# Two layers of graph messages on one core: table rows picked by the low bits of the source, and products summed with the input innermost

## The chip, the cores and the metric

One core of one Trainium2 chip runs the kernel. The metric is the device time of one execution in microseconds; the time before the change is 4211.98 us, the median of three runs (4211.09 to 4219.41).

## What is computed

A graph of 12,500 nodes with 32 features and 212,500 directed edges (src, dst), sorted by dst. Each layer normalises the nodes, makes one message an edge out of the source's row, and sums the messages at the destination:

```
h = relu(layernorm(x))
# layer 0
msgs = (h * rsqrt(deg_out))[src]
x = x + relu((segment_sum(msgs, dst) * rsqrt(deg_in)) @ W + b)
h = relu(layernorm(x));  s = h[:, :8];  v = h[:, 8:].reshape(n, 8, 3)
# layer 1, an edge: w = (relu(edge_feat @ W1 + b1) @ W2 + b2).reshape(4, 8, 8)
m0 = a * (einsum('ei,eio->eo', s[src] * sh0, w_000) + c * einsum('eim,em,eio->eo', v[src], sh1, w_110))
m1 = a * (einsum('ei,em,eio->eom', s[src], sh1, w_011) + einsum('eim,eio->eom', v[src] * sh0, w_101))
x = x + segment_sum([m0, m1], dst) + [s @ si_w0, v @ si_w1]
```

In each einsum i runs over 8 inputs, o over 8 outputs. Every edge has weights of its own, so the products with w are elementwise work and not one product of matrices.

## The kernel before

The text calls the reference's layer 0 "layer 1" and its layer 1 "layer 2", as the code's semaphores do. Edges are padded to 208 chunks of 1024, each 8 tiles of 128 edges. A tile has one edge a partition. Four chunks make one iteration of a loop, each with a slot j of its own in a ring of four (`RING`).

**Gathers.** GpSimd fetches the source rows of a tile with one indirect DMA (L431, `g<-table,idx`): 128 rows of 128 B from a table in device memory, by indices that SP's queue loaded ahead (L338, L349, L406). GpSimd does nothing else. A slot is refilled when the chunk four earlier has been used: in layer 1 by the one-hot counter (`onehot1_ready`), in layer 2 by `d_ready`, which L1136 raises.

**Layer 1.** At the start 32 chunks are gathered from x itself (`x_rows`, 256 gathers) while VectorE and TensorE count the degrees; they are kept in `acc_b`. Then the normalised table, `table1`, is stored, and gathers come from it. For 64 chunks (`beside_early`) two of the kept chunks are worked in beside every four new ones. The last 112 chunks (`alone`) gather only 7 of their 8 tiles. The eighth is *made*: the whole table lies on chip, split into three bf16 parts (`split`, L1108 to L1111), node groups on the partitions. VectorE compares the key of each of the tile's 128 sources with the partition's key (`make_source`: L955 cuts the key out of the source, L959 compares, two key groups an operation), TensorE multiplies that selector with the three parts of each group (`source_rows`, L641), and VectorE keeps the node that the rest of the source names (`choose`: L968 masks, L974 sums). Before the change the key is `source >> 4` in seven groups of 128 keys, and a key has 16 neighbouring nodes, 512 columns: 7 x 3 products of 512 columns a chunk. `whole` is loaded by SP (L372, L374) behind the store of `table1`, ahead of the index loads of L349. The row is ready before TensorE's window sums (L607) of that chunk and VectorE's add (L918).

**Layer 2.** For each chunk TensorE computes the hidden layer (L714) and the 256 weights of each edge (L726) in two halves of four tiles, into PSUM. ScalarE scales the gathered rows into `q` (`coefs`: eight L558, one L559) once all eight gathers of the chunk have landed. VectorE then runs, in this order, one chunk after the other:

- `d_coefs(c)`: the one-hot L906 of the chunk; then, when ScalarE's `q` is there, `vsh` (L1132) and its sum over three components (L1136);
- `products(c, 0)`: L1147 and L1152 multiply three groups and one group of 64 weights by `q` into `prod_b`; L1158 multiplies two groups into `prod_a`, whose sums TensorE makes; L1163 sums `prod_b` over the inputs;
- `products(c, 1)`, the same for the other half;
- `join_sums(c - 1)`: two adds L918 of the sums of the chunk before; `finish_messages(c)`: L1172, which lets TensorE sum the chunk (`messages_ready`) and SP load its next `sh` (L409);
- where a block of 512 nodes is complete, copies L1215 and L1216 and later L1221 for its output; 25 blocks in all.

Then the one-hot of chunk c + 1 follows. `prod_b` holds each group as (input, output) with the output innermost:

```
                dve.tensor_reduce(
                    msg_b[:, b, 4 * h:4 * h + 4, 0:32].rearrange("p t (g o) -> p t g o", o=MUL),
                    prod_b[:, h, :, :, :].rearrange("p t g (i o) -> p t g o i", o=MUL),
                    AX, ALU.add).then_inc(reduced, 1)
```

so that L1163 reads the eight terms of one sum 8 words apart.

Of the kernel before, what the change touches and what calls it, by code (L numbers as in the profile page):

```python
# [26 lines left out]
ALU = mybir.AluOpType  # L27
# [6 lines left out]
P = 128  # L34
# [8 lines left out]
TILES = 8  # L43
# [25 lines left out]
GROUP = 16  # L69
GROUP_LOG = GROUP.bit_length() - 1  # L70
GROUPS = -(-NODES // (P * GROUP))
# [4 lines left out]
def gnn_program(nc, x_rows, src_all, src_chunks, src_rows, dst_all, dst_chunks, edge_t, sh_chunks,  # L76
                w_l0, b_l0, w1, b1, w2, skip_w, sel_a, sel_b, ident_in, out):
    assert EARLY % RING == 0 and REG_ITERS > A_ITERS + 1
    assert BLOCKS % TABLE_PARTS == 0
    assert CHUNKS % (2 * HB // TILES) == 0 and CHUNKS % 2 == 0  # L80
    with ExitStack() as ctx:
# [69 lines left out]
        flat_b = prod_b[:, :, :, :, :].rearrange("p h t g k -> p (h t g k)")  # L151
# [26 lines left out]
        flat_q = q[:, :, :, :].rearrange("p b t k -> p (b t k)")  # L178
# [135 lines left out]
        def _(sp):  # L314
# [52 lines left out]
            for k in range(2):  # L367
# [104 lines left out]
        def _(act):  # L472
# [105 lines left out]
        def _(pe):  # L578
# [54 lines left out]
            def source_rows(m, b):  # L633
# [5 lines left out]
                for k in range(GROUPS):  # L639
                    for n in range(3):  # L640
                        mm = pe.matmul(ps[:, R_BANK + b, :], source[:, b, k, :], split[n][:, k, :],  # L641
# [129 lines left out]
        def _(dve):  # L771
# [55 lines left out]
            for iota, m in ((iota_p, P), (iota_r, NR)):  # L827
# [14 lines left out]
                                   GROUP - 1, None, ALU.bitwise_and))  # L842
# [34 lines left out]
            dve.memset(whole[:, GROUPS - 1, :], 0.0).then_inc(whole_clear, 1)  # L877
# [71 lines left out]
            def make_source(m, j, b, load):  # L949
# [5 lines left out]
                dve.tensor_scalar(key, keys[:, j, :], GROUP_LOG, None, ALU.logical_shift_right).then_inc(key_ready, 1)  # L955
# [7 lines left out]
            def choose(m, c, j, b):  # L963

                if isinstance(m, int) and m >= M_ALL:
# [5 lines left out]
                    in1=ps[:, R_BANK + b, :].rearrange("p (b f) -> p b f", f=FEAT),  # L971
# [135 lines left out]
            dve.wait_ge(whole_in, 32)  # L1107
# [18 lines left out]
            def d_coefs(i, j):  # L1126
# [9 lines left out]
                dve.tensor_reduce(q[:, b, :, 0:MUL], vsh[:, :, :, :], AX, ALU.add).then_inc(d_ready, 1)  # L1136
# [3 lines left out]
            def products(c, j, h):  # L1140
# [4 lines left out]
                qt = q[:, b, 4 * h:4 * h + 4, :]  # L1145
# [6 lines left out]
                dve.tensor_tensor(  # L1152
                    prod_b[:, h, :, 3, :].rearrange("p t (i o) -> p t i o", o=MUL),
                    w[:, :, 192:256].rearrange("p t (i o) -> p t i o", o=MUL),
                    qt[:, :, 40:48, None].to_broadcast([P, 4, MUL, MUL]), ALU.mult).then_inc(prodb_ready, 1)
                if h == 0:
                    dve.wait_ge(d_ready, c + 1)
                dve.tensor_tensor(  # L1158
                    prod_a[:, b, 4 * h:4 * h + 4, :].rearrange("p t (k o) -> p t k o", o=MUL),
                    w[:, :, 0:128].rearrange("p t (k o) -> p t k o", o=MUL),  # L1160
# [141 lines left out]
```

## Time and profile before

| what | value |
|---|---|
| median of 3 runs | 4211.98 us |
| the profiled execution | 4211.46 us, span 4209.6 us |
| TensorE: matmul busy, weight loads busy | 3353.3 us (80%), 2290.1 us (54%) |
| VectorE busy | 3165.8 us (75%) |
| ScalarE busy | 747.8 us (18%) |
| GpSimd busy | 3168.0 us (75%) |
| mean granted TensorE clock | 0.853 of full |
| layer 1 from the kept rows / from the table / with made rows / layer 2 | until 334 / 1016 / 2024 / 4209.6 us |

A busy share counts the time in which an engine runs an instruction; the time that GpSimd takes from the end of one gather to the start of the next isn't in it. The shares are means over stages that differ: in layer 2 TensorE and VectorE are each busy nine tenths of the time, in the first part of layer 1 four to five tenths.

### The profile page before, as it was taken

The page shows a single profiled execution, that of the slowest core. Times are in us where ns is not written, and L with a number is a line of the kernel's source. Part 1 is how long each engine was busy: PE and PEld are TensorE (multiplying, and loading weights), DVE is VectorE, ACT ScalarE, POOL GpSimd, SP SyncE. Part 2 cuts the span into 40 slices and gives each one's busy share as a digit, 9 for nine tenths or more (in the row PEclk, how much of TensorE's full clock was granted, in tenths as well). Part 3 has the DMA queues.
Part 4 walks back from the last instruction along what each step waited for, and adds up shares of the span by engine and source line. Part 5 has one row for each costly group of instructions (what it writes and reads, how often), then busy time and mean ns, then how long its engine had stood idle before and what let it go on. Part 6 is the DMA issues. An engine that isn't in the chain of part 4 may idle for free.

```text
span 4209.6 us, 73975 instructions
## 1 busy us (share of the span) xinstructions
PE 3353.3 (80%) x19374; PEld 2290.1 (54%) x19375; DVE 3165.8 (75%) x6094; ACT 747.8 (18%) x2428; POOL 3168.0 (75%) x3222
## 2 busy tenths in 40 slices
PE   4653444444788888777799999999999999999998
PEld 3543444443444444433466666666666666666666
DVE  9994444444666666555599898989999999998998
ACT  0000000001000000000333332333333333333332
POOL 7777777777777777777677777777777777777775
PEclk9998555555888888888899998999989999999998
DMA  2012111111111111111111111111111111111111
GB/s 54 14 34 51 38 38 38 38 38 27 21 23 22 22 23 23 22 22 22 24 30 28 28 29 28 28 28 29 28 28 29 29 28 28 30 28 28 28 29 18
DMA packets 237528, 120.99 MB, mean 29 GB/s; under 512 B 148944, under 2 KB 224785, under 8 KB 237393
## 3 DMA queue, kind: packets, MB, share of 16 engines
q0 software_dynamic: 102912, 52.90, 8.8%
q1 hardware_dynamic: 123241, 48.20, 5.1%
q10 hardware_dynamic: 11344, 19.53, 1.4%
q8 instruction: 12, 0.20, 0.0%
q14 instruction: 19, 0.16, 0.0%
HBM read 115.44 MB, written 4.92 MB: 29 GB/s over the span
## 4 chain that ended last, share of the span: by engine, by line
POOL 66%; issue 25%; DVE 3%; PE 2%; DVEq 1%; DMA 1%; ACT 1%; POOLq 1%; SPq 0%; ACTq 0%
POOL g L431 66%; PE ps L641 1%; PE ps L607 1%; DMA g<-table,idx 1%; ACT acc_b L537 0%; PE ps L673 0%; DVE prod_a L959 0%; DVE prod_a L968 0%; DMA idx<-src_chunks 0%; DVEq L923 0%; DVEq L922 0%; DVE prod_b L1147 0%; POOLq L429 0%; ACT q L558 0%; DVE onehot L906 0%
## 5 line engine op out<-in xcount | busy, mean ns | idle before, releaser
L431 POOL DMA_INDIRECT g<-table,idx x2960 | 2913.8, 984 | 932.4 <-issue 895.0
L726 PE MATMUL ps<-w_s,hid 128*128 128x256 f32 x3328 | 899.5, 417 | 1.9 <-DVE prod_a L1158 1.6
L726 PEld LDWEIGHTS ps<-w_s,hid 128*128 128x128 f32 x3328 | 643.0, 203 | 452.1 <-issue 366.6
L1163 DVE TENSOR_REDUCE msg_b<-prod_b 128x128 f32<-128x1024 f32 x416 | 828.3, 1991 | 0.0
L641 PE MATMUL ps<-split_s,prod_a 128*128 128x512 bf16 x1568 | 537.2, 428 | 70.0 <-DVE prod_a L959 69.5
L918 DVE TENSOR_TENSOR acc_a<-acc_a,ps 33x68 f32 (+1 forms) x416 | 90.2, 217 | 529.5 <-PE ps L607 438.0
L546 ACT ACTIVATE hid<-ps,b_s 64x512 f32<-64x512 f32 x416 | 282.4, 679 | 1157.2 <-PE ps L714 1155.1
L714 PE MATMUL ps<-ef,w_s 32*64 32x512 f32 x832 | 480.7, 659 | 6.5 <-issue 6.4
L607 PE MATMUL ps<-onehot,g 128*33 128x68 f32 x2816 | 269.0, 267 | 266.0 <-issue 168.0
L607 PE MATMUL ps<-onehot,prod_a 128*128 128x68 f32 x3328 | 410.3, 277 | 78.0 <-issue 69.8
L607 PEld LDWEIGHTS ps<-onehot,prod_a 128*128 128x128 f32 x3328 | 401.6, 194 | 123.9 <-issue 116.5
L558 ACT ACTIVATE q<-g,sh 128x32 f32<-128x32 f32 x1664 | 374.5, 309 | 291.5 <-DMA g<-table,idx 287.7
L607 PEld LDWEIGHTS ps<-onehot,g 128*33 128x33 f32 x2816 | 233.2, 139 | 331.5 <-issue 303.4
L1147 DVE TENSOR_TENSOR prod_b<-ps,q 128x768 f32<-128x768 f32 x416 | 394.6, 949 | 17.8 <-PE ps L726 17.8
L906 DVE TENSOR_TENSOR onehot<-iota_all,dst_rel 128x544 f32<-128x544 f32 x416 | 299.7, 721 | 61.0 <-issue 52.8
L641 PE MATMUL ps<-xc,prod_a 128*128 128x512 bf16 x784 | 331.3, 423 | 0.0
L641 PEld LDWEIGHTS ps<-split_s,prod_a 128*128 128x128 bf16 x1568 | 159.0, 107 | 285.5 <-issue 98.8
L431 POOL DMA_INDIRECT g<-x_rows,idx x256 | 253.7, 991 | 80.1 <-issue 77.5
L1158 DVE TENSOR_TENSOR prod_a<-ps,q 128x512 f32<-128x512 f32 x416 | 283.4, 681 | 0.0
L590 PE MATMUL ps<-acc_b 128*128 128x100 bf16 x1664 | 172.5, 273 | 123.1 <-DVE acc_b L855 123.1
L607 PE MATMUL ps<-onehot,msg_b 128*56 128x68 f32 x3328 | 248.3, 230 | 0.0
L590 PEld LDWEIGHTS ps<-acc_b 128*128 128x128 bf16 x1664 | 148.5, 126 | 147.1 <-DVE acc_b L855 147.1
(127 smaller groups left out, 2759.0 us busy)
## 6 DMA issues: line engine op xcount, KB each, us to landing
g<-table,idx POOLq DMA_INDIRECT x2960
ef<-edge_t SPq DMA_DIRECT2D x208, 128.0 KB
ef<-src_rows ACTq DMA_DIRECT2D x31, 512.0 KB
prod_b<-src_rows SPq DMA_DIRECT2D x112, 64.0 KB, 2.9
idx<-src_chunks SPq DMA_DIRECT2D x416, 4.0 KB
g<-x_rows,idx POOLq DMA_INDIRECT x256
sh<-sh_chunks SPq DMA_DIRECT2D x208, 16.0 KB
table<-hn ACTq DMA_DIRECT2D x5, 320.0 KB, 3.6
```

Of the source, the lines that this page charges most:

```text
L431: pool.indirect_dma_start(out=g[:, j, t, 0:FEAT], out_offset=None, in_=table, in_offset=bass.IndirectOffsetOnAxis(ap=idx[:, j, t:t + 1], a ...
L546: act.activation(hid[0:HID, h, :], ps[0:HID, H_BANK + h, :], ACT.Relu, bias=b1_s[:, 0:1]).then_inc(hidden_ready, 1)
L558: act.activation(q[:, j % 2, t, 8:40], g[:, j, t, 0:FEAT], ACT.Copy, scale=sh[:, j, t, 0:1])
L590: mm = pe.matmul(deg, oh_p[:, b, t // QUAD, :, t % QUAD], oh_r[:, b, t // QUAD, :, t % QUAD], start=False, stop=False, skip_group_check=True)
L607: mm = pe.matmul(ps[0:m, S_BANK + b, col:col + WIN], r, oh(t), start=(t == 0), stop=(t == TILES - 1))
L641: mm = pe.matmul(ps[:, R_BANK + b, :], source[:, b, k, :], split[n][:, k, :], start=(k == 0 and n == 0), stop=(k == GROUPS - 1 and n == 2))
L714: pe.matmul(ps[0:HID, H_BANK + h, :], w1_s[32 * j:32 * j + 32, :], ef[32 * j:32 * j + 32, 512 * h:512 * h + 512], start=True, stop=True, t ...
L726: mm = pe.matmul(w_ps[h][:, t, :], hid[:, h, P * t:P * t + P], w2_s[:, :], start=True, stop=True)
L906: dve.tensor_tensor(onehot[:, b, :, :], iota_all[:, None, 0:WIN].to_broadcast([P, TILES, WIN]), dst_rel[:, bass.ds(c * TILES, TILES)][:, : ...
L1147: dve.tensor_tensor(prod_b[:, h, :, 0:3, :].rearrange("p t m (i o) -> p t m i o", o=MUL), w[:, :, 128:192].rearrange("p t (i o) -> p t i o ...
L1158: dve.tensor_tensor(prod_a[:, b, 4 * h:4 * h + 4, :].rearrange("p t (k o) -> p t k o", o=MUL), w[:, :, 0:128].rearrange("p t (k o) -> p t ...
L1163: dve.tensor_reduce(msg_b[:, b, 4 * h:4 * h + 4, 0:32].rearrange("p t (g o) -> p t g o", o=MUL), prod_b[:, h, :, :, :].rearrange("p t g (i ...
```

## The change

Two edits.

*Made rows.* The key of a source is its lower ten bits, in eight groups of 128 keys; the nodes of a key are 1024 apart, 13 at most. So the parts have 8 x 416 columns for 7 x 512, TensorE makes 8 x 3 products of 416 columns, `choose` compares `source >> 10` with 13 places, and the fourth L959 covers two groups where it covered one. `whole` is loaded by nine DMAs, whose rows are 128 B apart from their neighbours, where there were two with runs of 2 KB.

*Layer 2's sums.* `prod_b` holds each group as (output, input), the input innermost; the two weight groups that go there are transposed on the host, and `q` is laid out as [half, group, tile, input]. L1147, L1152 and L1158 multiply the same elements in another order. L1163 reads neighbours.

```diff
-GROUP = 16
-GROUP_LOG = GROUP.bit_length() - 1
-GROUPS = -(-NODES // (P * GROUP))
+GROUPS = 8
+KEYS = GROUPS * P
+KEY_LOG = KEYS.bit_length() - 1
+GROUP = -(-NODES // KEYS)
+FULL, LAST = NODES // KEYS, NODES % KEYS // P
+WHOLE_LOADS = GROUPS + 1
...
-        q = sb("q", [P, 2, TILES, 48])
+        q = sb("q", [P, 2, 2, 6, 4, MUL])
...
-        prod_b = sb("prod_b", [P, 2, 4, 4, 64])
+        prod_b = sb("prod_b", [P, 2, 4, 4, MUL, MUL])
...
-            full = GROUPS - 1
-            sp.dma_start(whole[:, 0:full, :], table1[0:full * P * GROUP, :].rearrange(
-                "(k p b) f -> p k (b f)", p=P, b=GROUP)).then_inc(whole_in, 16)
-            sp.dma_start(whole[0:(NODES - full * P * GROUP) // GROUP, full, :], table1[full * P * GROUP:, :].rearrange(
-                "(p b) f -> p (b f)", b=GROUP)).then_inc(whole_in, 16)
+            by_key = table1[0:FULL * KEYS, :].rearrange("(b k p) f -> k p b f", k=GROUPS, p=P)
+            for k in range(GROUPS):
+                sp.dma_start(whole[:, k, 0:FULL * FEAT].rearrange("p (b f) -> p b f", f=FEAT),
+                             by_key[k]).then_inc(whole_in, 16)
+            sp.dma_start(whole[:, 0:LAST, FULL * FEAT:], table1[FULL * KEYS:, :].rearrange(
+                "(k p) f -> p k f", p=P)).then_inc(whole_in, 16)
...
-                    act.activation(q[:, j % 2, t, 8:40], g[:, j, t, 0:FEAT], ACT.Copy, scale=sh[:, j, t, 0:1])
-                act.activation(q[:, j % 2, :, 40:48], g[:, j, :, 0:MUL], ACT.Copy).then_inc(coefs_ready, 1)
+                    act.activation(q[:, j % 2, t // 4, 1:5, t % 4, :],
+                                   g[:, j, t, 0:FEAT].rearrange("p (g i) -> p g i", i=MUL), ACT.Copy,
+                                   scale=sh[:, j, t, 0:1])
+                act.activation(q[:, j % 2, :, 5, :, :],
+                               g[:, j, :, 0:MUL].rearrange("p (h t) i -> p h t i", h=2), ACT.Copy).then_inc(coefs_ready, 1)
...
-                                   GROUP - 1, None, ALU.bitwise_and))
+                                   KEY_LOG, None, ALU.logical_shift_right))
...
-            dve.memset(whole[:, GROUPS - 1, :], 0.0).then_inc(whole_clear, 1)
+            dve.memset(whole[:, LAST:, FULL * FEAT:], 0.0).then_inc(whole_clear, 1)
...
-                dve.tensor_scalar(key, keys[:, j, :], GROUP_LOG, None, ALU.logical_shift_right).then_inc(key_ready, 1)
+                dve.tensor_scalar(key, keys[:, j, :], KEYS - 1, None, ALU.bitwise_and).then_inc(key_ready, 1)
...
                 dve.tensor_tensor(
-                    prod_b[:, h, :, 0:3, :].rearrange("p t m (i o) -> p t m i o", o=MUL),
-                    w[:, :, 128:192].rearrange("p t (i o) -> p t i o", o=MUL)[:, :, None, :, :].to_broadcast([P, 4, 3, MUL, MUL]),
-                    qt[:, :, 16:40].rearrange("p t (m i) -> p t m i", m=3)[:, :, :, :, None].to_broadcast([P, 4, 3, MUL, MUL]),
-                    ALU.mult)
+                    here[:, 0:3, :, :, :].rearrange("p m t o i -> p m t (o i)"),
+                    w[:, None, :, 128:192].to_broadcast([P, 3, 4, MUL * MUL]),
+                    qt[:, 2:5, :, None, :].to_broadcast([P, 3, 4, MUL, MUL]), ALU.mult)
...
                 dve.tensor_reduce(
-                    msg_b[:, b, 4 * h:4 * h + 4, 0:32].rearrange("p t (g o) -> p t g o", o=MUL),
-                    prod_b[:, h, :, :, :].rearrange("p t g (i o) -> p t g o i", o=MUL),
-                    AX, ALU.add).then_inc(reduced, 1)
+                    msg_b[:, b, 4 * h:4 * h + 4, 0:32].rearrange("p t (g o) -> p g t o", o=MUL),
+                    here, AX, ALU.add).then_inc(reduced, 1)
```

## Rows read from the trace of the kernel before

**Rows 1.** The page's chain that ended last: shares of the span by engine.
```profile
POOL 66%; issue 25%; DVE 3%; PE 2%; DVEq 1%; DMA 1%; ACT 1%; POOLq 1%; SPq 0%; ACTq 0%
```

**Rows 2.** GpSimd's waits: us, times, longest; the span, then 980 to 1080 us.
```profile
POOL g L431 <- issue: 972.4, 3189, 0.3
POOL g L431 <- DMA table<-hn: 18.9, 1, 18.9
...
POOL g L431 <- DVE onehot L906: 11.8, 2, 8.2
```

**Rows 3.** Gathers: ns min/median/max, 335 to 1016 us; busy and mean, made rows, layer 2.
```profile
L431 POOL DMA_INDIRECT g<-table,idx x522: 943/947/2258, 335.2 to 1014.8; - x174
...
L431 POOL DMA_INDIRECT g<-table,idx x756 | 735.8, 973 | 241.7 <-issue 224.7 <-DVE onehot L906 17.0
...
L431 POOL DMA_INDIRECT g<-table,idx x1620 | 1587.0, 980 | 494.0 <-issue 493.4 <-DMA idx<-src_chunks 0.3 <-DVE q L1136 0.3
```

**Rows 4.** Timeline, GpSimd and VectorE, near 2983 us: start us, us.
```profile
2983.36 2.01 POOL L431 DMA_INDIRECT g<-table,idx  x1 [0.30 <-issue]
...
2983.22 0.41 DVE L1216 COPY hn<-acc_b 96x512 f32 x1
2983.55 0.71 DVE L906 TENSOR_TENSOR onehot<-iota_all,dst_rel 128x544 f32<-128x544 f32 x1
2984.19 0.38 DVE L1132 TENSOR_TENSOR vsh<-g,sh 128x192 f32<-128x192 f32 x1
```

**Rows 5.** Timeline, GpSimd and VectorE, an ordinary chunk of layer 2.
```profile
2953.29 0.95 POOL L431 DMA_INDIRECT g<-table,idx  x1 [0.31 <-issue]
...
2960.79 0.94 POOL L431 DMA_INDIRECT g<-table,idx  x1 [0.30 <-issue]
...
2963.29 0.99 POOL L431 DMA_INDIRECT g<-table,idx  x1 [0.30 <-issue]
...
2954.08 0.39 DVE L1132 TENSOR_TENSOR vsh<-g,sh 128x192 f32<-128x192 f32 x1 [0.68 <-ACT q L559]
...
2962.46 0.34 DVE L1172 TENSOR_TENSOR msg_b<-msg_b,sh 128x192 f32<-128x192 f32 x1
2962.73 0.73 DVE L906 TENSOR_TENSOR onehot<-iota_all,dst_rel 128x544 f32<-128x544 f32 x1
2964.11 0.39 DVE L1132 TENSOR_TENSOR vsh<-g,sh 128x192 f32<-128x192 f32 x1 [0.65 <-ACT q L559]
```

**Rows 6.** VectorE's groups by form over the span: busy us, mean ns, idle before.
```profile
L1163 DVE TENSOR_REDUCE msg_b<-prod_b 128x128 f32<-128x1024 f32 x416 | 828.3, 1991 | 0.0
...
L1147 DVE TENSOR_TENSOR prod_b<-ps,q 128x768 f32<-128x768 f32 x416 | 394.6, 949 | 17.8 <-PE ps L726 17.8
...
L959 DVE TENSOR_TENSOR prod_a<-prod_a,first 128x256 bf16<-128x256 int32 x336 | 122.9, 421 | 3.8
L968 DVE SCALAR_TENSOR_TENSOR prod_a<-iota_all,low,ps 128x512 f32<-128x512 f32 x112 | 119.8, 1070 | 72.5 <-PE ps L641 72.4
...
L974 DVE TENSOR_REDUCE g<-prod_a 128x32 f32<-128x512 f32 x112 | 76.8, 686 | 3.8
```

**Rows 7.** Timeline of VectorE after the last gather.
```profile
4188.63 1.99 DVE L1163 TENSOR_REDUCE msg_b<-prod_b 128x128 f32<-128x1024 f32 x1
```

**Rows 8.** The chain that ended last, where the made rows begin: start us, us.
```profile
1018.02 3.90 DVE acc_b L1109
...
1029.52 6.53 PE ps L641 x21
```

**Rows 9.** DMA: issue of the table load; its KB and us to landing; two queues.
```profile
342.93 0.38 SPq L372 DMA_DIRECT2D acc_b<-table  x1
...
acc_b<-table SPq DMA_DIRECT2D x1, 1536.0 KB, 8.4
...
q0 software_dynamic: 102912, 52.90, 8.8%
q1 hardware_dynamic: 123241, 48.20, 5.1%
```

More of the change, by code:

```diff
@@ L78, in gnn_program @@
     assert EARLY % RING == 0 and REG_ITERS > A_ITERS + 1
-    assert BLOCKS % TABLE_PARTS == 0
+    assert BLOCKS % TABLE_PARTS == 0 and NODES == FULL * KEYS + LAST * P and GROUP == FULL + 1
     assert CHUNKS % (2 * HB // TILES) == 0 and CHUNKS % 2 == 0
@@ L149, in gnn_program @@
         dst_i, src_i, src_p, src_b, src_r = (acc_a[:, k * T_ALL:(k + 1) * T_ALL].bitcast(I32) for k in range(5))
-        flat_b = prod_b[:, :, :, :, :].rearrange("p h t g k -> p (h t g k)")
+        flat_b = prod_b[:, :, :, :, :, :].rearrange("p h g t o i -> p (h g t o i)")
         dst_c = flat_b[0:CHUNKS // 2, 0:2 * CHUNK].bitcast(I32).rearrange("q (s e) -> q s e", s=2)
@@ L177, in gnn_program @@
         low_i = acc_a[:, 5 * T_ALL:5 * T_ALL + CHUNKS].bitcast(I32)
-        flat_q = q[:, :, :, :].rearrange("p b t k -> p (b t k)")
+        flat_q = q[:, :, :, :, :, :].rearrange("p b h g t i -> p (b h g t i)")
         early_g = flat_q[:, 0:TILES * (FEAT + 1)].rearrange("p (t f) -> p t f", f=FEAT + 1)
@@ L640, in source_rows @@
                     for n in range(3):
-                        mm = pe.matmul(ps[:, R_BANK + b, :], source[:, b, k, :], split[n][:, k, :],
+                        mm = pe.matmul(ps[:, R_BANK + b, 0:GROUP * FEAT], source[:, b, k, :], split[n][:, k, :],
                                        start=(k == 0 and n == 0), stop=(k == GROUPS - 1 and n == 2))
@@ L970, in choose @@
                     in0=iota_all[:, 0:GROUP, None].to_broadcast([P, GROUP, FEAT]), scalar=low[:, bass.ds(c, 1)],
-                    in1=ps[:, R_BANK + b, :].rearrange("p (b f) -> p b f", f=FEAT),
+                    in1=ps[:, R_BANK + b, 0:GROUP * FEAT].rearrange("p (b f) -> p b f", f=FEAT),
                     op0=ALU.is_equal, op1=ALU.mult).then_inc(chosen_ready, 1)
@@ L1106, in _ @@
             dve.wait_ge(table1_out, 16 * TABLE_PARTS)
-            dve.wait_ge(whole_in, 32)
+            dve.wait_ge(whole_in, 16 * WHOLE_LOADS)
             link(dve.tensor_copy(split[0], whole))
@@ L1135, in d_coefs @@
                 dve.wait_ge(vsh_ready, c + 1)
-                dve.tensor_reduce(q[:, b, :, 0:MUL], vsh[:, :, :, :], AX, ALU.add).then_inc(d_ready, 1)
+                dve.tensor_reduce(q[:, b, :, 0, :, :], vsh[:, :, :, :].rearrange("p (h t) i m -> p h t i m", h=2),
+                                  AX, ALU.add).then_inc(d_ready, 1)
             onehot2_ready = sem("onehot2_ready")
@@ L1144, in products @@
                 w = w_ps[h]
-                qt = q[:, b, 4 * h:4 * h + 4, :]
+                qt = q[:, b, h, :, :, :]
+                here = prod_b[:, h, :, :, :, :]
                 dve.wait_ge(weights_ready, k + 1)
                 dve.tensor_tensor(
-                    prod_b[:, h, :, 0:3, :].rearrange("p t m (i o) -> p t m i o", o=MUL),
-                    w[:, :, 128:192].rearrange("p t (i o) -> p t i o", o=MUL)[:, :, None, :, :].to_broadcast([P, 4, 3, MUL, MUL]),
-                    qt[:, :, 16:40].rearrange("p t (m i) -> p t m i", m=3)[:, :, :, :, None].to_broadcast([P, 4, 3, MUL, MUL]),
-                    ALU.mult)
+                    here[:, 0:3, :, :, :].rearrange("p m t o i -> p m t (o i)"),
+                    w[:, None, :, 128:192].to_broadcast([P, 3, 4, MUL * MUL]),
+                    qt[:, 2:5, :, None, :].to_broadcast([P, 3, 4, MUL, MUL]), ALU.mult)
                 dve.tensor_tensor(
-                    prod_b[:, h, :, 3, :].rearrange("p t (i o) -> p t i o", o=MUL),
-                    w[:, :, 192:256].rearrange("p t (i o) -> p t i o", o=MUL),
-                    qt[:, :, 40:48, None].to_broadcast([P, 4, MUL, MUL]), ALU.mult).then_inc(prodb_ready, 1)
+                    here[:, 3, :, :, :],
+                    w[:, :, 192:256].rearrange("p t (o i) -> p t o i", i=MUL),
+                    qt[:, 5, :, None, :].to_broadcast([P, 4, MUL, MUL]), ALU.mult).then_inc(prodb_ready, 1)
                 if h == 0:
@@ L1269 @@
     w2 = np.concatenate([w2[:, 3 * mm:], w2[:, :mm], w2[:, 2 * mm:3 * mm], w2[:, mm:2 * mm]], axis=1)
+    w2 = np.concatenate([w2[:, :2 * mm], w2[:, 2 * mm:].reshape(HID + 1, 2, MUL, MUL).transpose(0, 1, 3, 2).reshape(
+        HID + 1, 2 * mm)], axis=1)
     skip = np.zeros((FEAT, FEAT), np.float32)
```

6 lines of the change are left out of this document (3 added, 3 removed).

## The prediction

> **What bounds the kernel now.** I read the page first. No engine is full, but the chain that ended last is GpSimd's gathers and the time between them, 66% and 25% [rows 1]. GpSimd's waits say what "between" is [rows 2]: 972 us over 3189 gaps that wait for nothing, 0.305 us each, and under 40 us of real waits, 18.9 of them for the table at the change of layers and 11.8 where the made rows begin. So the program is a string of 3216 gathers. The free pace of one is 0.947 + 0.305 = 1.252 us [rows 3], eight a chunk are 10.02 us, and neither VectorE nor TensorE appears in the string. What they do counts only where it lengthens a gather, starves it at a boundary, or stands in the tail.
>
> The gathers are not all at the free pace. In layer 2 the mean is 980 ns against a median of 947 [rows 3]: 33 ns on each of 1664 gathers, 55 us in all, or 0.264 us a chunk. Where this comes from is seen in two places. The gather at 2983.36 took 2.01 us: under it VectorE ran a copy, the one-hot L906 and L1132 back to back until 2984.57, and the gather ended 0.80 us after that [rows 4]. A free gather lasts 0.95, so it asks for something about 0.13 us after its start, is held until VectorE's train of such operations ends, and then does its other 0.8 us. The gather at 2963.29 agrees: L906 ended 0.17 us after its start and it took 0.99, held by 0.04 [rows 5]. The gather at 2960.79 lay under the reduction L1163 (VectorE's work between L1132 and L1172) and took 0.94: a reduction holds nothing, and the mean over layer 2 leaves no room for the multiplies to hold any. The Trainium skill, SBUF — State Buffer, section SBUF: two separate sides, says that VectorE and GpSimd share one pair of SBUF ports as an exclusive lock, so that GpSimd cannot write descriptors while VectorE holds it; these rows agree.
>
> The pair L1172, L906 is the longest such train in an ordinary chunk: 2962.46 to 2963.46, 1.00 us [rows 5], against 1.25 us between gathers. It fits between two askings with 0.25 us to spare, and in this chunk it does. A chunk that is not late is locked to the gathers: last gather, landing, ScalarE's q, L1132 (it waits for ScalarE [rows 5]), the products, L1172, L906. So the pair sits at one fixed place against the gathers, chunk after chunk.
>
> **The change, part by part.**
>
> *Sum over the inputs, layer 2.* The reduction L1163 reads its eight terms 32 bytes apart now and takes 1991 ns for 1024 elements; L974 reads neighbours and takes 686 for 512 [rows 6]. An operation of this engine costs some 150 ns and then a price an element; L974's is (686-150)/512 = 1.047 ns, so 1024 neighbours cost about 1.22 us, 0.77 less. Bounds: 1.99, nothing saved, and 1.07, no start at all; I take 1.22, as L974 is the same operation. Over 416 reductions VectorE gets 320 us back. Elements, operands and engines of the multiplies stay; L1147 (949 ns) and the others keep their price, bounded by one more start, 0.15 us, in either direction. ScalarE's eight scalings write runs of 8 instead of 32; same count, taken at the same price.
>
> What the 320 us buy: nothing directly, since VectorE waits for ScalarE already [rows 5] and GpSimd waits for neither. But both reductions of a chunk lie between L1132 and L1172, so the pair moves 1.54 us earlier against L1132, and L1132 is tied to the gathers. In the chunk shown, the pair goes from 2962.46 to 2960.92, and it ends at 2961.92. A gather starts at 2960.79 and asks at 2960.92. The pair lands on the asking to the hundredth. If the gather asks first, the pair is free. If VectorE is first, the gather is held to 2961.92, 1.00 us. After a held gather the rest of the string, and the next landing, are 1.00 us later, while the pair just done was not: the next pair comes 1 us sooner against its gather, ends before the asking, and holds nothing. So at most every second chunk pays. With a chance p that a free chunk is held, the share of chunks that pay is p/(1+p). The lag of L1132 behind the gather before it is 0.79 in one chunk and 0.82 in the next [rows 5], so it wanders by some hundredths, as far as the margin. Bounds: p = 0 gives 0, p = 1 gives 0.5 us a chunk, 104 us. The estimate stands on the edge, so I take p = 0.6, a little over even: a share of 0.375, of 1.00 us each, over 208 chunks: 78 us, against 55 now: **+23 us**.
>
> *The tail.* After the last gather there are both halves' reductions on the way to the last sums; the first starts at 4188.63 [rows 7], nothing runs beside them that they wait for, and each gives 0.77: **-1.5 us**.
>
> *The start of the made rows.* GpSimd waits 11.8 us there [rows 2] behind splitting the table, the selectors, the first row products and choosing. The split's four passes (3.90 us one of the long ones [rows 8]) go over 3328 instead of 3584 elements, 7% of about 11.8: -0.85. 24 products of 416 columns are 9984 columns for 21 x 512 = 10752: -7% on 6.53 us [rows 8], twice, -0.9. L968 writes 416 instead of 512 elements, with a stride of 13 words for 16: 1070 ns [rows 6] becomes 0.9 at the present price an element and 0.6 at L974's; I take 0.9, -0.17 twice; L974 -0.1 twice. The fourth selector operation L959 covers two groups instead of one; with two it takes 421 ns [rows 6], 150 of them its start, so a group is +0.14. Together **-2.2 us**, 0 to -3 as bounds.
>
> *The made rows themselves, 112 chunks.* VectorE and TensorE have room there: GpSimd runs 756 gathers at a mean of 973 [rows 3], and its only other waits are at the start. The added 0.14 us of selector work, two inputs in SBUF, could hold a gather: nothing at best, 0.14 x 112 = 15 us at worst. Holding costs 26 ns x 7 = 0.18 us a chunk now for some 2.5 us of such work (L906, the key, L959), so 0.14 more is worth 0.01: **+1 us**.
>
> *Loading the table by key.* Two loads become nine on SP's queue, and runs of 2 KB become 12,800 runs of 128 B; the bytes stay. Today's large load is issued at 342.93 and lands in 8.4 us [rows 9]. Behind it in the queue are the index loads of the next four chunks. GpSimd needs the first of them 32 gathers after 335.2 [rows 3]: 335.2 + 32 x 1.25 = 375. Lower bound: 8.4 us, as the bytes are the same. A packet costs 5.1% x 16 x 4209.6 / 123,241 = 28 ns on SP's queue and 8.8% x 16 x 4209.6 / 102,912 = 58 on GpSimd's [rows 9]; 12,800 over 16 engines are 22 or 46 us. SP's nine issues take some 3.5 us at 0.38 each. So the table is in at 351, 369 or 393; the first two are hidden by the gathers in flight, the third costs about 14 us after its index load. I take 22 us, SP's own price: **0**. The table itself is not read before the split, near 1018 [rows 8].
>
> *The rest.* One more link among VectorE's first operations, 0.15 us, delays the table by as much; the smaller clearing (L877) is off every path. Masks and shifts trade one for one. Nothing.
>
> **Sum**: 23 - 1.5 - 2.2 + 1 = +20 us on the profiled execution's 4211.5, so 4231; the median of the runs, 4212.0, stands 0.5 above it, which changes nothing.
>
> **The rivals.**
> *The pair slips through.* The same shift, with the pair a little later than worked out: from about 0.03 us later up to 0.25 it lies between two askings in every ordinary chunk. Six multiplies, a ScalarE chain and the landing stand in the sum, and 10 ns more in each of them would do. Then only chunks with copies (a block leaving, as at 2983.36 [rows 4]; 25 blocks, some 0.4 us each) pay: 10 us are left of 55. 4211.5 - 45 - 2.7 = 4164. For it: the edge is that near. Against: the shift of 1.54 is well founded and puts the pair on the asking, not behind it.
> *Break-even.* p near 0.35 gives 0.26 us a chunk, as much as is paid now: 4209. It needs a middle share by chance.
> *The key loads are late.* The 46 us case: gathers stand 14 us for indices, 4245. Against: SP's mean packet. The Trainium skill, DMA: Bandwidth & Descriptors, section Specifications, puts full rate at 512 B and more, with extra work below; 128 B is below, and the rows above have no packet of this size apart. By that rule the load takes longer than its bytes say, and the time goes towards 4245; whether a run of 128 B costs more than those packets, no row shows.
> *The reduction does not get faster* (the price is one of the shape, not of the stride): the pair stays, and 4209 comes out; 686 for 512 speaks against it.
>
> **How the numbers follow.** Forecast (the pair holds gathers in a third to half of the chunks, 4215 to 4262) 0.46; slipping through, with halfway cases, 4160 to 4200, 0.28; break-even and a reduction that gains nothing 0.20; late loads 0.06. This measurement can tell about 0.2%, 8.4 us. Slower by more takes most of the first and the last, 0.49; within takes break-even and the edge of the first, 0.22; faster 0.29. The range for 8 in 10 reaches from the slipping case to all pairs held, 4164 to 4262; the likeliest case alone has 4215 to 4262.
>
> **What would show it.** L1163 near 1.22 us; L1172 6.8 us behind L1132 instead of 8.4; layer 2's mean gather near 995 ns (0.375/8 = 47 above 947), with held gathers of about 1.9 us under L906 in every second or third chunk; a mean near 955 is the slipping case. GpSimd's wait where the made rows begin near 9.5 us; no wait for indices near 375 us. VectorE's busy share falls by some 8 points and the time does not follow. Wrong it would be made by the lag of L1132, a few hundredths of a microsecond, or by GpSimd waiting for something that is not in its waits now.

## The result, and the profile after

The changed kernel takes 4462.45 us (median of 8 runs, 4455.24 to 4465.05) against 4211.53 us for the kernel before beside it (8 runs, 4205.28 to 4219.41): a ratio of 1.0595, 95% interval 1.0583 to 1.0606. It is 251 us slower, and the time lies far outside the range. The profiled execution took 4474.12 us, with a span of 4472.3. Of the 25 executions of the kernel before that were timed beside the first experiments, one took 10716.15 us; it has no trace, its cause is open, and no ratio here counts it.

The page of the changed kernel: its chain by engine, and the groups of the gathers from x and from the table. All lines from L82 on have moved by 3 to 9.

```profile
POOL 68%; issue 23%; DVE 3%; PE 2%; DMA 1%; DVEq 1%; ACT 1%; POOLq 1%; SPq 0%; ACTq 0%
...
L435 POOL DMA_INDIRECT g<-table,idx x2960 | 2927.4, 989 | 931.5 <-issue 897.7
...
L435 POOL DMA_INDIRECT g<-x_rows,idx x256 | 505.2, 1973 | 79.9 <-issue 77.5
```

The chain is the same string of gathers as before [rows 1], but the 256 gathers from x take 505.2 us for 253.7 before, and their mean of 1973 ns against a usual 947 is not spread over them. The timeline of GpSimd and VectorE in the changed kernel shows where it is (start us, us; L852 is the links, L853 and L854 two casts, L862 the comparisons of the degree count):

```profile
33.73 1.22 POOL L435 DMA_INDIRECT g<-x_rows,idx  x1 [0.30 <-issue]
35.25 1.46 POOL L435 DMA_INDIRECT g<-x_rows,idx  x1 [0.30 <-issue]
37.01 1.16 POOL L435 DMA_INDIRECT g<-x_rows,idx  x1 [0.30 <-issue]
38.48 253.16 POOL L435 DMA_INDIRECT g<-x_rows,idx  x1 [0.30 <-issue]
291.94 0.95 POOL L435 DMA_INDIRECT g<-x_rows,idx  x1 [0.30 <-issue]
...
32.30 1.47 DVE L852 TENSOR_SCALAR first<-part 128x1 f32<-128x1 f32 x8
33.80 1.03 DVE L853 CAST msg_b<-acc_a 128x1664 bf16<-128x1664 int32 x1
34.86 1.03 DVE L854 CAST acc_b<-acc_a 128x1664 bf16<-128x1664 int32 x1
35.92 1.43 DVE L862 TENSOR_TENSOR acc_b<-prod_a,msg_b 128x512 bf16<-128x512 bf16 x4
...
38.38 1.43 DVE L862 TENSOR_TENSOR acc_b<-prod_a,msg_b 128x512 bf16<-128x512 bf16 x4
...
289.53 1.29 DVE L862 TENSOR_TENSOR acc_b<-prod_a,acc_b 128x400 bf16<-128x400 bf16 x4
```

One gather lasts 253 us. VectorE's 832 comparisons run from 35.92 to 290.82 without a gap, each starting before the one ahead has ended (by 0.08 us at first, by up to 0.18 later), and the gather ends at 291.64, 0.82 us after the last of them. That is the held gather of [rows 4], with its 0.80 us behind the end of the train, 250 times as long.

In the kernel before, the same train lies over the gathers and holds none of them for long. Its timeline at the same place (L845 links, L846 and L847 casts, L855 comparisons):

```profile
33.74 2.09 POOL L431 DMA_INDIRECT g<-x_rows,idx  x1 [0.30 <-issue]
36.13 1.19 POOL L431 DMA_INDIRECT g<-x_rows,idx  x1 [0.30 <-issue]
37.62 0.94 POOL L431 DMA_INDIRECT g<-x_rows,idx  x1 [0.30 <-issue]
38.87 0.95 POOL L431 DMA_INDIRECT g<-x_rows,idx  x1 [0.30 <-issue]
...
32.30 1.28 DVE L845 TENSOR_SCALAR first<-part 128x1 f32<-128x1 f32 x7
33.62 1.03 DVE L846 CAST msg_b<-acc_a 128x1664 bf16<-128x1664 int32 x1
34.68 1.03 DVE L847 CAST acc_b<-acc_a 128x1664 bf16<-128x1664 int32 x1
35.74 1.43 DVE L855 TENSOR_TENSOR acc_b<-prod_a,msg_b 128x512 bf16<-128x512 bf16 x4
...
38.22 1.44 DVE L855 TENSOR_TENSOR acc_b<-prod_a,msg_b 128x512 bf16<-128x512 bf16 x4
...
40.72 1.45 DVE L855 TENSOR_TENSOR acc_b<-prod_a,msg_b 128x512 bf16<-128x512 bf16 x4
```

What differs ahead of the train is one link: 1.47 us for eight against 1.28 for seven, so that casts and train begin 0.18 us later against gathers that have not moved (33.73 and 33.74). In the kernel before, gathers then start every 1.25 us while VectorE's batches of eight comparisons start every 2.50 (38.22, 40.72): two gathers a batch, at the same two places of it each time. In the changed kernel a batch takes 2.46 (35.92, 38.38).

A window of the changed kernel under the train (us; busy time and count of PE, PEld, DVE, ACT, POOL; granted clock, DMA share, GB/s) shows what the held gather does:

```profile
100.00:200.00 100.00, 67.80 (x656) 58.31 (x653) 100.00 (x328) 0.00 (x0) 100.00 (x1) 1.00 0.00 0
```

From 100 to 200 us nothing moves by DMA; GpSimd counts as busy all the while, so the page's busy share and GpSimd's waits hide the stall. VectorE then has no use for the time in which it ran alone: its longest wait becomes 252.2 us, at L808, for ScalarE's root, because ScalarE keeps the gathered rows in order ahead of it.

GpSimd's waits in the changed kernel over its span (us in total, times, longest), for [rows 2], whose last row has the start of the made rows alone; over the span the kernel before has 17.3 us in 20 waits for the one-hot, and 3.5 in 5 for the indices:

```profile
POOL g L435 <- issue: 975.2, 3198, 0.3
...
POOL g L435 <- DVE onehot L913: 14.4, 14, 8.1
POOL g L435 <- DMA idx<-src_chunks: 2.7, 3, 2.1
```

The gathers of the changed kernel in the stretch of the made rows and in layer 2 (busy us, mean ns), for [rows 3]; in the kernel before the same 785 and 1664 gathers have means of 984 and 979:

```profile
L435 POOL DMA_INDIRECT g<-table,idx x785 | 782.8, 997 | 249.5 <-issue 235.4 <-DVE onehot L913 14.1
...
L435 POOL DMA_INDIRECT g<-table,idx x1664 | 1632.4, 981 | 526.2 <-issue 506.8 <-DMA table<-hn 19.1 <-DMA idx<-src_chunks 0.3
```

VectorE's groups by form (busy us, mean ns), for [rows 6]: the reduction, the selector, and the choice of the node:

```profile
L1171 DVE TENSOR_REDUCE msg_b<-prod_b 128x128 f32<-128x1024 f32 x416 | 503.1, 1209 | 0.0
...
L966 DVE TENSOR_TENSOR prod_a<-prod_a,first 128x256 bf16<-128x256 int32 x448 | 160.9, 421 | 3.8
L975 DVE SCALAR_TENSOR_TENSOR prod_a<-iota_all,low,ps 128x416 f32<-128x416 f32 x112 | 103.8, 927 | 63.4 <-PE ps L648 63.1
```

The span grew by 262.7 us. By the start of the last gather of each stage and of the last of all, that is +251.3 in the gathers from x, +0.9 in the chunks beside them, +9.0 where the rows are made, +2.8 in layer 2 and -1.4 in the tail.

### The profile page after: what moved, and what is told of

Same layout as the page of the kernel before. It is cut to its first block, busy times and chain, and to the rows that moved or that the text cites. A ratio compares the mean times of both kernels' runs of the same rounds, so it can differ in the third digit from the quotient of the medians.

```text
span 4472.3 us, 74655 instructions
## 1 busy us (share of the span) xinstructions
PE 3303.0 (74%) x19710; PEld 2323.6 (52%) x19711; DVE 2834.0 (63%) x6095; ACT 747.8 (17%) x2428; POOL 3433.1 (77%) x3222
## 4 chain that ended last, share of the span: by engine, by line
POOL 68%; issue 23%; DVE 3%; PE 2%; DMA 1%; DVEq 1%; ACT 1%; POOLq 1%; SPq 0%; ACTq 0%
POOL g L435 68%; DMA g<-table,idx 1%; PE ps L614 1%; PE ps L680 1%; PE ps L648 1%; ACT acc_b L541 0%; DVE prod_a L966 0%; DMA idx<-src_chunks 0%; DVE onehot L913 0%; DVE prod_a L975 0%; DVE hn L1102 0%; POOLq L433 0%; DVE ef L1085 0%; ACT root L511 0%; DVEq L930 0%
## 5 line engine op out<-in xcount | busy, mean ns | idle before, releaser
L648 PE MATMUL ps<-split_s,prod_a 128*128 128x416 bf16 x1792 | 534.5, 385 | 77.8 <-DVE prod_a L966 77.4
L435 POOL DMA_INDIRECT g<-x_rows,idx x256 | 505.2, 1973 | 79.9 <-issue 77.5
L1171 DVE TENSOR_REDUCE msg_b<-prod_b 128x128 f32<-128x1024 f32 x416 | 503.1, 1209 | 0.0
L721 PE MATMUL ps<-ef,w_s 32*64 32x512 f32 x832 | 469.2, 645 | 6.7 <-issue 6.5
L1139 DVE TENSOR_TENSOR vsh<-g,sh 128x192 f32<-128x192 f32 x208 | 81.7, 393 | 482.4 <-ACT q L565 477.6
L648 PE MATMUL ps<-xc,prod_a 128*128 128x416 bf16 x896 | 340.5, 380 | 0.0
L648 PEld LDWEIGHTS ps<-split_s,prod_a 128*128 128x128 bf16 x1792 | 185.1, 109 | 254.7 <-issue 89.3
```

What stands on the lines that cost most here:

```text
L435: pool.indirect_dma_start(out=g[:, j, t, 0:FEAT], out_offset=None, in_=table, in_offset=bass.IndirectOffsetOnAxis(ap=idx[:, j, t:t + 1], a ...
L648: mm = pe.matmul(ps[:, R_BANK + b, 0:GROUP * FEAT], source[:, b, k, :], split[n][:, k, :], start=(k == 0 and n == 0), stop=(k == GROUPS - ...
L721: pe.matmul(ps[0:HID, H_BANK + h, :], w1_s[32 * j:32 * j + 32, :], ef[32 * j:32 * j + 32, 512 * h:512 * h + 512], start=True, stop=True, t ...
L1171: dve.tensor_reduce(msg_b[:, b, 4 * h:4 * h + 4, 0:32].rearrange("p t (g o) -> p g t o", o=MUL), here, AX, ALU.add).then_inc(reduced, 1)
```

## The experiments

The theory after this reading: *where the train of comparisons meets the string of gathers* decides whether each gather slips in between two comparisons or one is held to the end, and the eighth link moved it. Rivals: the layout of layer 2, the other edits of the made rows, or a train that starts late, whatever its position.

**Seven links ahead of the train.** The changed kernel, with the eighth column written behind the count:

```diff
-            for k in range(GROUPS):
+            for k in range(GROUPS - 1):
                 link(dve.tensor_scalar(first[:, k:k + 1], part[:, :], float(P * k), None, ALU.add))
...
             link(dve.tensor_scalar(stat[:, 1, :], ps[:, H_BANK, 0:NR], 1.0, None, ALU.max))
...
+            link(dve.tensor_scalar(first[:, GROUPS - 1:GROUPS], part[:, :], float(P * (GROUPS - 1)), None, ALU.add))
```

> The changed kernel with the eighth column of first written after the degree count instead of ahead of it, so that the count's train of comparisons starts 0.18 us earlier, as it did before the change. Theory A (the extra link moves the train against the gathers, and one gather is then held until the train ends): no gather is held for long, 4460 falls to 4200 to 4225. Theory B (the new sizes and loads of the made rows bring the held gather, whatever the link): it stays near 4460.

Measured: 4213.36 us (10 runs, 4208.34 to 4219.51), ratio 0.9998 (0.9988 to 1.0008). The held gather is gone, and with it the whole loss. Without its eighth link the change makes no difference that can be measured.

**One link more in the kernel before.**

```diff
-            for k in range(GROUPS):
+            for k in (0, *range(GROUPS)):
```

> The kernel before with one column of first written twice: one more operation of 0.18 us ahead of the degree count, nothing else. Theory A: one gather is held for some 250 us, time near 4460. Theory B: 4212, as before.

Measured: 4462.17 us (4 runs), ratio 1.0589 (1.0572 to 1.0607). The gathers from x of this kernel up to 335 us (ns min/median/max, first and last start):

```profile
L431 POOL DMA_INDIRECT g<-x_rows,idx x58: 940/944/253179, 3.3 to 334.2; - x58
```

An instruction on 128 x 1 elements that computes nothing new costs what the whole change cost. Neither layout has a part in it.

**The layer 2 part alone.** The kernel before with the change's edits of `q`, `prod_b`, the products, the reduction and the order of the weights:

```diff
-        prod_b = sb("prod_b", [P, 2, 4, 4, 64])
+        prod_b = sb("prod_b", [P, 2, 4, 4, MUL, MUL])
...
-                    prod_b[:, h, :, :, :].rearrange("p t g (i o) -> p t g o i", o=MUL),
-                    AX, ALU.add).then_inc(reduced, 1)
+                    here, AX, ALU.add).then_inc(reduced, 1)
```

> The kernel before with layer 2's part of the change alone (input innermost). Theory A: no held gather at the start; the prediction's sum for this part is +23 -1.5, 4233; if the gathers of layer 2 are held as much as before (the profile of the changed kernel has 981 ns for 980), 4210 to 4215. A rival that puts the loss on this part: 4460.

Measured: 4205.07 us (10 runs), ratio 0.998 (0.9971 to 0.999): 9 us faster (4 to 12 by the interval), and layer 2's mean gather is 976 ns for 979. That is 5 us below the lower of the expected times. VectorE's 320 us buy next to nothing as the work is ordered.

**The made rows alone.** The kernel before with all other edits of the change, seven links ahead of the count and the eighth behind it:

```diff
-                dve.tensor_scalar(key, keys[:, j, :], GROUP_LOG, None, ALU.logical_shift_right).then_inc(key_ready, 1)
+                dve.tensor_scalar(key, keys[:, j, :], KEYS - 1, None, ALU.bitwise_and).then_inc(key_ready, 1)
```

> The changed kernel with layer 2 as before and with the eighth column of first written after the degree count. Theory A: 4212 within 12 us either way (the gathers beside the made rows have a mean of 14 ns more in the changed kernel, +10 us; the wait at their start 3 us less). Theory B: 4460.

Measured: 4221.78 us (10 runs), ratio 1.002 (1.001 to 1.003). The 785 gathers where rows are made have a mean of 995 ns for 984, 8.5 us over the stage: this part costs, and it is not the held gather that does it.

**A pause in the train.** The changed kernel, eighth link in its place, with VectorE waiting for its own batch before it starts the next:

```diff
                     wait(dve, hist_used, n - 1)
+                    wait(dve, hist_ready, n)
```

> The changed kernel, eight links ahead of the count as it is, but VectorE waits after each group of eight comparisons for its own last one, so that the train of comparisons has a pause every 2.4 us. Theory A1 (a gather that comes in the middle of a comparison is held until VectorE's train has a gap): the longest gather is 2 to 4 us and the time 4205 to 4220. Theory A2 (the gather waits for something of the degree count as a whole, TensorE or its end, and not for a gap): one gather of some 250 us or more stays, 4460.

Measured: 4249.97 us (4 runs), ratio 1.0071 (1.0054 to 1.0088). All 256 gathers from x (ns min/median/max, first and last start):

```profile
L435 POOL DMA_INDIRECT g<-x_rows,idx x256: 943/948/3849, 3.3 to 356.2; - x128
```

No gather lasts more than 3.85 us, about the longest of the kernel before (3.74). The pauses last 0.14 to 0.23 us. Each batch now meets two gathers. If a gather asks 0.12 us after its start and is let in 0.82 us before its end, one of the two asks in the pause or at its edge and comes in at once. The other asks in the middle of the fourth comparison and comes in at its end, at 42.53 in these lines, when the fifth comparison has already begun:

```profile
42.14 1.21 POOL L435 DMA_INDIRECT g<-x_rows,idx  x1 [0.30 <-issue]
...
41.09 1.43 DVE L863 TENSOR_TENSOR acc_b<-prod_a,msg_b 128x512 bf16<-128x512 bf16 x4 [0.23 <-DVE acc_b L863]
42.44 1.19 DVE L863 TENSOR_TENSOR acc_b<-prod_a,acc_b 128x400 bf16<-128x400 bf16 x4
```

Of the gathers under the train 104 pass in this second way. So the pauses do away with the long hold, as theory A1 expected, but its reason, that a gather which asks in the middle of a comparison needs a gap, does not hold for these 104. The expected time was missed by 30 us: 116 gathers now take over 1 us, for 11 before, and the stage takes 353.8 us for 331.4. The passage that the kernel before has by its position is better than a regular pause.

**One link less, and two more.** The kernel before with six links ahead of the count and one behind it, and with nine:

```diff
-            for k in range(GROUPS):
+            for k in range(GROUPS - 1):
...
+            link(dve.tensor_scalar(first[:, GROUPS - 1:GROUPS], part[:, :], float(P * (GROUPS - 1)), None, ALU.add))
```

```diff
-            for k in range(GROUPS):
+            for k in (0, 0, *range(GROUPS)):
```

> The kernel before with the last column of first written after the count: the train starts 0.18 us earlier. Theory A1 has two outcomes and none between: free (4205 to 4220) or held to the end of the train (4460). By the position in the train: four comparisons take 1.11, 1.17, 1.23, 1.29 or 1.34 us according to how many of the long and the short ones they hold, and a gather asks again 1.22 us after the last one was let in; only where the next four take 1.23 does it ask at a boundary. That is two positions of eight, so held is the likelier, 3 in 4. A rival, that only a later start than that of the kernel before is bad: 4212.

> The kernel before with two more operations of 0.18 us ahead of the count, the train 0.37 us later. Theory A1: free or held, nothing between, held 3 in 4 (4460). A rival, that what counts is one operation more or less and not the place against the gathers: 4460 surely.

Measured (one run each): 4212.45 us without a held gather, and 4467.2 us with one of 253.2. The first went against the 3 in 4 that had been worked out from the lengths of four comparisons; its gathers ask at a boundary all the same. So far "later is worse" would fit as well as position.

**Six and seven links more.** The kernel before with thirteen and fourteen links, about one gather's period later:

```diff
-            for k in range(GROUPS):
+            for k in (0, 0, 0, 0, 0, 0, *range(GROUPS)):
```

```diff
-            for k in range(GROUPS):
+            for k in (0, 0, 0, 0, 0, 0, 0, *range(GROUPS)):
```

> The kernel before with thirteen links for seven (six of them write the first column again). The casts and the train of comparisons then start 1.10 us later, which is 0.15 us short of one whole gather with its gap (1.25 us). Theory: what decides is where the casts and the train meet the string of gathers, and one period later they meet it as before: the first cast would start 0.26 us ahead of a gather (0.29 in the kernel with one link less, 0.12 in the kernel before; in the held kernel 0.07 behind it). So no long gather, 4210 to 4216 us. Rival: it is how late the train starts (every start later than the kernel before's is held) or how many links there are: a gather of 253 us and 4462 to 4468 us.

> The kernel before with fourteen links for seven. The casts start 1.29 us later, 0.04 us more than one gather with its gap: the first cast would start 0.08 us ahead of a gather, between the kernel before (0.12 ahead, free) and the changed kernel (0.07 behind, held), nearer to the first. By the theory of position it is more likely free, 4210 to 4216 us, but stands close to the edge, and a held gather (4462 to 4468 us) would put the edge between 0.08 and 0.12. By the rival (later is held) 4462 to 4468 us.

Measured (one run each): thirteen links 4223.68 us, free, though 8 us above the expected range; fourteen links 4455.06, held. The timeline of the kernel with thirteen:

```profile
35.33 1.97 POOL L431 DMA_INDIRECT g<-x_rows,idx  x1 [0.30 <-issue]
37.60 1.19 POOL L431 DMA_INDIRECT g<-x_rows,idx  x1 [0.30 <-issue]
...
35.09 1.03 DVE L846 CAST msg_b<-acc_a 128x1664 bf16<-128x1664 int32 x1
...
37.21 1.43 DVE L855 TENSOR_TENSOR acc_b<-prod_a,msg_b 128x512 bf16<-128x512 bf16 x4
```

and of the kernel with fourteen:

```profile
35.01 1.18 POOL L431 DMA_INDIRECT g<-x_rows,idx  x1 [0.30 <-issue]
36.49 1.45 POOL L431 DMA_INDIRECT g<-x_rows,idx  x1 [0.30 <-issue]
38.24 1.16 POOL L431 DMA_INDIRECT g<-x_rows,idx  x1 [0.30 <-issue]
39.71 253.19 POOL L431 DMA_INDIRECT g<-x_rows,idx  x1 [0.31 <-issue]
...
34.97 1.10 DVE L846 CAST msg_b<-acc_a 128x1664 bf16<-128x1664 int32 x1
...
37.16 1.43 DVE L855 TENSOR_TENSOR acc_b<-prod_a,msg_b 128x512 bf16<-128x512 bf16 x4
```

The train with thirteen links starts 1.47 us later than that of the kernel before, and later than each held one, and is free: lateness and the number of links fall, position stays. Of the last case I had expected the other side of the edge; its gather stood 0.04 us behind the first cast's start, where 0.08 had been worked out. Beside the other kernels (start of a gather less start of the first cast, from the timelines):

| kernel | gather after cast, us | gathers held by the casts, us | longest gather, us |
|---|---|---|---|
| six links | 0.29 | one, 1.91 | 3.7 |
| before, seven | 0.12 | one, 2.09 | 3.7 |
| thirteen | 0.24 | one, 1.97 | 4.1 |
| changed, seven ahead | 0.11 | one, 2.09 | 3.8 |
| fourteen | 0.04 | two, 1.18 and 1.45 | 253.2 |
| changed, eight | -0.07 | two, 1.22 and 1.46 | 253.2 |
| before, eight | -0.08 | two, 1.23 and 1.45 | 253.2 |
| nine | -0.27 | two, 1.41 and 1.46 | 253.2 |

The two casts are passed in one of two ways. A gather that starts 0.1 to 0.3 us behind the start of the first is held through most of both, and the next starts 0.39 us into the train; one that starts sooner lets a second one be held to the end of the second cast, and the next starts 1.09 us into the train. From there on each case repeats to 0.02 us. The edge lies between 0.04 and 0.10 us (0.10 is that of the layer 2 part alone). What lies behind it can be read from all thirteen traces: counted as 0.82 us before its end, the first gather is let in 0.32 to 0.33 us after the start of a cast (0.40 with fourteen links, where the first cast took 1.10 us for 1.03). It is the first cast where the gather started at most 0.04 us behind that cast's start, and the second where it started 0.10 us or more behind.

**The one-hot behind the sum.** The layer 2 part, with the one-hot of a chunk moved from its start, right behind `finish_messages` of the chunk before, to behind its sum L1136:

```diff
-                make_onehot(c, b, onehot2_ready)
                 dve.wait_ge(coefs_ready, c + 1)
...
                                   AX, ALU.add).then_inc(d_ready, 1)
+                make_onehot(c, b, onehot2_ready)
```

> The kernel before with layer 2's part of the change, and the one-hot of the next chunk made after the sum over three components and no longer right behind L1172. The gathers of layer 2 are held 53 us in all in the kernel with layer 2's part alone, nearly all under the pair L1172 and one-hot. If the place against the gathers decides, the one-hot then stands 0.24 to 0.96 us after a gather's start and L1172 0.73 to 1.08, both between two askings (0.10 and 1.35), and an ordinary chunk holds nothing: the mean gather of layer 2 falls from 976 to 950 to 960 ns, the time by 25 to 45 us to 4160 to 4180. If what counts is only how long VectorE runs such operations in a chunk, nothing changes: 4205.

Measured: 4174.93 us (4173.89 to 4178.56), ratio 0.9895 (0.9878 to 0.9911). The gathers of layer 2:

```profile
L431 POOL DMA_INDIRECT g<-table,idx x1664 | 1596.9, 960 | 526.3 <-issue 505.6 <-DMA table<-hn 19.1 <-DVE q L1138 0.9
```

The pair of [rows 5] was what cost, and the other outcome, 4205, fell: with 0.34 us left in its place and the 0.72 us of the one-hot elsewhere, the gathers of layer 2 take 28 us less than in the layer 2 part alone (1596.9 us for 1624.4).

**Both parts, the one-hot behind the sum.** The changed kernel with the eighth link behind the count and the same move of the one-hot.

```diff
-            for k in range(GROUPS):
+            for k in range(GROUPS - 1):
...
-                make_onehot(c, b, onehot2_ready)
...
                                   AX, ALU.add).then_inc(d_ready, 1)
+                make_onehot(c, b, onehot2_ready)
```

> The changed kernel with the eighth column of first written after the count (as in the run with seven links ahead) and with the one-hot of the destinations moved behind the sum over the vector components. If the one-hot's place beside the copy after the reductions is what holds gathers in layer 2, the mean gather of layer 2 falls to 950 to 962 ns as it did without the made-rows part, and the program takes 4180 to 4190 us: the 4213 of the run with seven links ahead less some 30 to 35. If the made rows by the low bits disturb this (their stage held 10 us more), it stays above 4195. Rival: the one-hot's move shifts something at the start as the eighth link did, and a gather of 250 us comes back: 4430 or more.

Measured: 4174.76 us (4 runs, 4171.94 to 4175.89), ratio 0.9914 (0.9895 to 0.9933). Layer 2's gathers:

```profile
L435 POOL DMA_INDIRECT g<-table,idx x1664 | 1586.4, 953 | 526.0 <-issue 504.6 <-DMA table<-hn 19.4 <-DVE q L1143 1.8
```

That is 5 us below the expected 4180 to 4190, since layer 2 loses another 10 us; the made rows give the same amount back (a mean of 995 ns again). It and the kernel without the made rows are the two best, and 37 to 45 us faster than the kernel before.

## Why the prediction was wrong

**The step that failed** is in *The rest*: "One more link among VectorE's first operations, 0.15 us, delays the table by as much [...] Nothing." The link's duration was about right (0.18 us) and its price was 251. What stood behind the nothing was that trains of VectorE had been looked for in layer 2 and in the made rows alone. The rule that I had read off two rows, that a gather is held to the end of a train, makes the longest train of the program its greatest risk: 832 comparisons without a gap, over 208 of the 256 gathers from x, nearly all of which ran at 0.94 to 0.95 us. That they did so although the rule would hold them for 250 us was the anomaly to look into, and I did not ask of it. No rival held it; the sentence that came nearest, GpSimd waiting for something that is not in its waits now, pointed at a wait, where a held gather counts as busy.

**How it comes about.** A gather asks about 0.1 us after its start and takes 0.82 us from being let in to its end. In the free kernels each one but the first asks as one comparison ends and the next begins, comes in, delays VectorE a little (the batch of 2.50 us for 2.46) and so meets the same place of the next half batch: 1.25 us on either side. In the held ones the second gather under the train (38.48) asks in the middle of a comparison, the first of the second batch in all four held kernels, and none of the 823 comparisons that follow lets it in at its start. The Trainium skill, SBUF — State Buffer, section SBUF: two separate sides, calls the port pair that VectorE and GpSimd share an exclusive lock, held for the whole instruction of whichever was first. The trace agrees that GpSimd is shut out entirely, and mostly on how long. Of the 318 gathers over 1 us in the kernel before, 250 came in at the end of an instruction under which they asked, 158 of them with the next one already running, and 47 came in one or two instructions later. The long one was out for far more than one instruction: one of the train takes 0.36 to 0.52 us, and the gather was out for 252. So the rule read off [rows 4], a hold to the end of the train, fails already for those 158. Why a boundary was not enough for this gather stays open: the gathers at 36.13 in the kernel before and 37.01 in the changed one, each the first under its train, and the 104 in the run with pauses asked in the middle of a comparison too, and came in at its end. What the runs show is that the position decides between the two outcomes; and against the train itself they have only two positions, a first gather that starts 0.39 or 1.09 us into it.

**The sum over the inputs.** Predicted 1.22 us, measured 1.209; the one-hot's pair stands 6.80 us behind L1139, as predicted (median of 208 chunks; 8.36 before); VectorE's busy share fell by 12 points, more than the 8 predicted, because the span is longer too (with seven links ahead it is 67% for 75%, the predicted 8), and the time did not follow. The price of the pair was mis-sized: +23 us predicted, +2.6 measured in gathers longer than 948 ns (58.1 us for 55.5), and a gain of 9 us in the runs of that part alone. The traces of one and the same layer 2 differ by more than that 2.6: the seven kernels with the old one have 53 to 73 us, the four with the new one and the one-hot in its place 53 to 58, so the sign is not known, but a loss of 23 did not come. The pair does land on the asking. Three chunks of the changed kernel, for [rows 5]:

```profile
3199.03 1.23 POOL L435 DMA_INDIRECT g<-table,idx  x1 [0.30 <-issue]
...
3209.31 1.55 POOL L435 DMA_INDIRECT g<-table,idx  x1 [0.30 <-issue]
...
3219.92 1.31 POOL L435 DMA_INDIRECT g<-table,idx  x1 [0.30 <-issue]
...
3209.06 0.34 DVE L1179 TENSOR_TENSOR msg_b<-msg_b,sh 128x192 f32<-128x192 f32 x1
3209.33 0.71 DVE L913 TENSOR_TENSOR onehot<-iota_all,dst_rel 128x544 f32<-128x544 f32 x1
```

The holds are 0.28, 0.60 and 0.36 us, where the forecast had one chunk pay 1.00 and the next nothing. Few chunks pay nearly all of it: of the 183 without a copy, 14 pay 0.75 us or more. By the ends of the holds the one-hot makes 116 gathers pay, 0.40 us each, where 0.375 of 208 chunks were to pay 1.00. Before, fewer gathers were held for longer (126 over 1 us in layer 2, 166 after) for the same sum. Of the rivals, break-even is the one that this term came to, by another arithmetic than the one given for it.

**The made rows.** Predicted +1 us and -2.2 at their start; measured +10.1 in gathers longer than 948 ns (39.8 us for 29.7) and -1.1 in the gaps. The four kernels with this part and no long hold have 39 to 43 us, the eight without it 28 to 32. The selector's 0.14 us was priced by the share of its busy time; what it seems to do is shift the one-hot and the key against the gathers: holds that end beside the key (L955 before, L962 after) are 70 gathers and 28 us for 40 and 16. This is read from the trace alone; no run took the selector apart. At the start, the chain of the changed kernel (for [rows 8]):

```profile
1270.13 3.64 DVE acc_b L1116
...
1281.09 6.38 PE ps L648 x24
```

The split gave what was predicted (7%); the 24 narrower products gave 2% (6.38 us for 6.53) instead of 7.

**The table by key.** Predicted 0, measured 0: GpSimd's waits for indices are 2.7 us for 3.5. The working was off all the same. The nine issues hold SP's queue much longer than the 3.5 us worked out; its timeline:

```profile
593.55 12.04 SPq L376 DMA_DIRECT2D acc_b<-table  x8
605.64 1.39 SPq L378 DMA_DIRECT2D acc_b<-table  x1
607.38 12.89 SPq L352 DMA_DIRECT2D idx<-src_chunks  x3
```

An issue costs 1.5 us against the 0.38 of [rows 9], and the index loads stand behind 13.5 us of them; the kept gathers cover that. The bytes are the same, and the queue's packets grew by 12,112, near the 12,800 expected.

**The tail**: -1.5 predicted, -1.4 measured.

Without the held gather the changed kernel takes 4213 us, 18 below the forecast: 20 us too much for the pair, 9 too little for the made rows, and some 7 that no term accounts for, within the spread of its runs (4208 to 4220).

## What to carry to other kernels

Where GpSimd issues gathers, list every train of VectorE operations without a gap that lies over them, the longest first, also where the gathers run well now: a train that they pass without loss can hold one to its end after an edit ahead of it as small as one instruction of 0.18 us. A held gather counts as busy, so look at the longest duration of a group, not at waits or shares. And ask of a saving what it moves: taking 0.7 us a chunk out of a pair that lay under the asking gave some 30 us here, and 320 us of VectorE's time gave 9.

## What was not expected of the hardware

- The outcome has two values and nothing between: eight kernels that differ by 0.18 us steps or by a column written elsewhere took 4212 to 4224 or 4455 to 4467 us. One step of 0.18 us decides over 250.
- Gathers pass a gapless train of 832 comparisons at 0.94 to 0.95 us each when each asks at a boundary; the batch then takes 2.50 us, twice the gathers' period, for 2.46 in the changed kernel.
- Pauses of 0.14 to 0.23 us every eight comparisons, with which no gather lasts over 3.85 us, cost more (stage 353.8 us) than the passage without them (331.4).
- A gather that waits is let in at the end of a comparison 104 times in that run, with the next already begun, and by none of 823 in the changed kernel.
- Nine loads with runs of 128 B took 13.5 us to issue, where one with runs of 2 KB took 0.38.
